# A modulated attention and gating kernel on eight cores: batch 0's keys projected in stacked form, and the start-up written out anew

## The chip, the cores and the metric

The kernel runs on all 8 cores of one Trainium2 chip. Each core takes 64 of the 512 queries of each of 8 batches (token `core + 8n`), and all keys. The metric is the device time of the slowest core in microseconds (us), the median of several runs.

## What is computed

```python
h = layernorm(x) * (1 + ca) + sa                    # ca, sa: modulation of each batch
c_kv  = h @ W_dkv.T                                 # 64 wide
q_lat = einsum(h @ W_dq.T @ W_uq.T, k_eff)          # 16 heads of 8
attn  = softmax(causal(q_lat @ c_kv.T / sqrt(8)))
x = x + ga * (attn @ c_kv @ v_eff)
h = layernorm(x) * (1 + cb) + sb
for b in 0..7:                                      # gates run over the batches
    c = sigmoid(h[b]@wf.T + c@uf.T + bf) * c + sigmoid(h[b]@wi.T + c@ui.T + bi) * tanh(h[b]@wc.T + c@uc.T + bc)
x = x + gb * tanh(h @ wo.T + c @ uo.T + bo)
```

## The kernel before

Weights are folded first: `WQ3`, `WK` and `WV` come from five small products (`set_mm`) and the copies between them, so that queries, keys and values are one projection each of the normalised rows `hT`. The query weights are repeated three times side by side (96 columns for a group of four heads), since each score is a product over 96 rows: high, low and high part of the keys against high, high and low part of the queries.

Each batch goes through the same steps. VectorE takes the row statistics (`stats1`), GpSimd the inverse root (`power`) and the normalised rows (`normalise`: a subtraction and a multiplication), TensorE turns them (`turn`), ScalarE applies the modulation (`modulate`). TensorE projects `keys`, `values` and `queries`. Keys and queries are split in two parts, ScalarE copying the high one (`high_keys`, `high_queries`), VectorE subtracting for the low one (`low_keys`, `low_queries`). The stacked form of the keys, 96 rows for each of four groups, is made by memory: `keys_out` writes both parts to a scratch tensor in HBM, three loads of `keys_in` bring them back. GpSimd stacks the queries (`stack_queries`). Then come eight `row_scores` products, each of which VectorE reduces to a row maximum (`reduce`); the maxima are turned, split and sent as two more rows of the stacked queries (`turn_maxima`, `copy_maxima`, `low_maxima`, `maxima_in`). At last five `scores` products with an exponential each (`exp`), and the weighted sums of the values (`weigh`).

Five in-order queues work beside each other, tied by semaphores. Their order is written out by hand in slots `s` from -4 to 7. Slot `s` holds turn, keys, values and queries of batch `s+4`, row scores of batch `s+2`, turned maxima of batch `s+1`, scores of batch `s`, weighted sums of batch `s-1`; `stats1` and `normalise` run one batch further on. Slots -4 to -1 are the start-up, in which not all of this is there, and `keep_clock_early` puts products on TensorE whose result nobody reads. After slot -4 VectorE makes the rest of the modulation, `residual_gates` and `masks`, after slot -3 TensorE spreads the gates over 128 rows with 32 products. The end (`last_step`) is written out too.

In the rows below L750 is the helper `mm`, which issues every product, and so its row is told by its tiles.

## Time and profile before

| | |
|---|---|
| median of 3 runs | 135.21 us (135.12 to 135.77) |
| profiled execution, its own time | 134.67 us |
| its span on the slowest core (core 7) | 132.8 us |
| spans of the eight cores | 130.6 to 132.8 us |
| busy on that core | PE 86%, DVE 65%, ACT 46%, POOL 38% |

PE is TensorE's products, PEld its weight loads, DVE is VectorE, ACT ScalarE, POOL GpSimd, SPq the queue of SyncE that issues most transfers. Times of the trace count from the start of the span. The views used are the page, the list of cores, the timeline (instructions in order of time), groups of instructions of one shape, and a table of stretches.

### The profile page before, as it was taken

The page shows a single profiled execution, that of the slowest core. Times are in us where ns is not written, and L with a number is a line of the kernel's source. Part 1 is how long each engine was busy: PE and PEld are TensorE (multiplying, and loading weights), DVE is VectorE, ACT ScalarE, POOL GpSimd, SP SyncE. Part 2 cuts the span into 40 slices and gives each one's busy share as a digit, 9 for nine tenths or more (in the row PEclk, how much of TensorE's full clock was granted, in tenths as well). Part 3 has the DMA queues.
Part 4 walks back from the last instruction along what each step waited for, and adds up shares of the span by engine and source line. Part 5 has one row for each costly group of instructions (what it writes and reads, how often), then busy time and mean ns, then how long its engine had stood idle before and what let it go on. Part 6 is the DMA issues. An engine that isn't in the chain of part 4 may idle for free.

```text
span 132.8 us, 3270 instructions; the slowest of 8 cores (130.6 to 132.8 us)
## 1 busy us (share of the span) xinstructions
PE 114.8 (86%) x1210; PEld 90.6 (68%) x1210; DVE 86.8 (65%) x337; ACT 60.7 (46%) x132; POOL 50.2 (38%) x47
## 2 busy tenths in 40 slices
PE   6668888599987889899799799989999996999950
PEld 2147475396756659589479579878789795998630
DVE  6737629516899696985986995795956434075533
ACT  2200253244333775855956756544462734643230
POOL 8395265590866638494494070220000001010100
PEclk9999999958999999999999999999999999999995
DMA  3995028985976795644734354090000000000002
GB/s 78 222 318 194 2 87 222 230 252 133 251 202 140 236 221 177 149 97 158 174 65 160 114 128 162 9 230 10 0 2 5 2 10 0 0 5 0 5 0 81
DMA packets 8145, 15.04 MB, mean 113 GB/s; under 512 B 896, under 2 KB 1600, under 8 KB 8128
## 3 DMA queue, kind: packets, MB, share of 16 engines
q1 hardware_dynamic: 7552, 13.27, 36.3%
q10 hardware_dynamic: 576, 1.55, 4.6%
q8 instruction: 10, 0.16, 0.5%
q14 instruction: 7, 0.06, 0.1%
HBM read 10.30 MB, written 4.46 MB: 111 GB/s over the span
## 4 chain that ended last, share of the span: by engine, by line
PE 56%; DVE 22%; issue 9%; DMA 5%; ACT 4%; POOL 1%; POOLq 0%; SPq 0%; ACTq 0%; DVEq 0%
PE psM L750 20%; PE psB L750 12%; PE psY L750 8%; PE psA L750 7%; DMA W<-w 5%; DVE psA L548 4%; PE psG L750 2%; PE psG L897 2%; DVE xn L627 2%; ACT hT L351 2%; DVE stat L520 2%; DVE Qn L537 2%; PE psM L760 2%; DVE gsign L635 1%; PE psG L859 1%
## 5 line engine op out<-in xcount | busy, mean ns | idle before, releaser
L548 DVE CUSTOM_DVE_ANT_0 psA<-psA,causal_a 128x256 f32<-128x256 f32 x64 | 35.4, 568 | 17.6 <-PE psA L750 17.1
L391 ACT ACTIVATE P<-psB 128x512 f32<-128x512 f32 x40 | 23.8, 596 | 19.0 <-PE psB L750 18.9
L750 PE MATMUL psA<-Kst,Qst 96*128 96x256 f32 x64 | 26.3, 433 | 2.6 <-DVE bm L548 2.5
L750 PE MATMUL psB<-Qst,Kst 98*128 98x256 f32 (+3 forms) x128 | 24.4, 303 | 0.0
L750 PEld LDWEIGHTS psB<-Qst,Kst 98*128 98x128 f32 x128 | 18.8, 192 | 2.3 <-issue 1.7
L294 POOL TENSOR_TENSOR Qst<-Qn,W 96x1024 fp32r<-96x1024 f32 x8 | 15.1, 1890 | 9.6 <-PE psB L750 6.4
L302 POOL TENSOR_TENSOR rstd<-varp,expo 128x1 f32<-128x1 f32 (+1 forms) x5 | 2.8, 568 | 40.0 <-DVE varp L594 40.0
L750 PEld LDWEIGHTS psA<-Kst,Qst 96*128 96x128 f32 x64 | 12.3, 196 | 6.0 <-DVE bm L548 5.1
L272 POOL TENSOR_TENSOR rstd<-varp,expo 128x4 f32<-128x4 f32 x8 | 8.1, 1012 | 16.7 <-DVE varp L527 16.5
L750 PE MATMUL psM<-share 128*128 128x384 bf16 (+2 forms) x46 | 13.9, 330 | 0.0
L750 PE MATMUL psY<-share 128*128 128x256 bf16 (+1 forms) x38 | 11.8, 383 | 1.0 <-POOL share L267 1.0
L750 PEld LDWEIGHTS psM<-WV,hT 128*128 128x128 f32 x64 | 8.5, 196 | 3.3 <-issue 3.1
L750 PE MATMUL psM<-hT,WQ 128*96 128x64 f32 x64 | 9.0, 299 | 1.9 <-DVE Kn L531 1.9
L750 PE MATMUL psB<-causal_b,ident_b 128*128 128x128 bf16 (+2 forms) x48 | 10.6, 248 | 0.0
L750 PE MATMUL psY<-P,Va 128*32 128x32 f32 (+3 forms) x512 | 10.6, 235 | 0.0
L750 PE MATMUL psM<-hT,WK 128*128 128x512 f32 x16 | 9.6, 683 | 1.1 <-ACT hT L351 1.1
L750 PEld LDWEIGHTS psY<-P,Va 128*32 128x32 f32 x512 | 9.7, 110 | 1.2 <-issue 0.6
L750 PE MATMUL psM<-WV,hT 128*128 128x128 f32 x64 | 8.7, 279 | 1.0 <-DVE mxl L554 1.0
L750 PEld LDWEIGHTS psM<-hT,WQ 128*96 128x96 f32 x64 | 7.7, 179 | 2.7 <-DVE Kn L531 2.7
L351 ACT ACTIVATE hT<-psM,modc 128x512 f32<-128x512 f32 x8 | 6.2, 775 | 6.5 <-PE psM L760 6.4
L548 DVE DVE_READ_ACCUMULATOR2_ANT bm<- 128x1 f32 x64 | 8.5, 133 | 0.2
L284 POOL TENSOR_TENSOR xn<-xn,rstd 128x512 f32<-128x512 f32 x7 | 7.3, 1040 | 1.0
(132 smaller groups left out, 188.2 us busy)
## 6 DMA issues: line engine op xcount, KB each, us to landing
Kst<-scratch SPq DMA_DIRECT2D x24, 256.0 KB, 4.2
scratch<-Kn SPq DMA_DIRECT2D x8, 512.0 KB, 3.8
X<-xk SPq DMA_DIRECT2D x8, 256.0 KB, 5.0
W<-w ACTq DMA_DIRECT2D x1, 768.0 KB, 10.1
W<-w ACTq DMA_DIRECT2D x1, 384.0 KB, 6.3
XO<-xo SPq DMA_DIRECT2D x1, 256.0 KB, 5.5
out<-XO SPq DMA_DIRECT2D x2, 128.0 KB, 1.8
W<-w ACTq DMA_DIRECT2D x1, 199.0 KB, 4.7
```

The lines of the kernel that those rows point to most:

```text
L272: pool.tensor_tensor(rstd[:, b % 2], varp[:, b % 2], expo[:, :], ALU.pow).then_inc(S["rstd1"], 1)
L284: pool.tensor_tensor(xn[:, j], xn[:, j], rstd[:, j].unsqueeze(2).to_broadcast([128, NT, C]), ALU.mult)\
L294: pool.tensor_tensor(Qst[b % KBUF][0:STACK].rearrange("p g (j h q) -> p (g j) h q", j=NT, h=HG), q.unsqueeze(2).to_broadcast([STACK, n, HG ...
L302: pool.tensor_tensor(rstd2[p], varp2[p], expo[p, 0:1], ALU.pow).then_inc(S["rstd2_done"], 1)
L351: act.activation(hT[:, b % 2], psM[:, 0], ACT.Identity, bias=modc[:, 0, b:b + 1], scale=modc[:, 1, b:b + 1]).then_inc(S["h_done"], 1)
L391: act.activation(P[b % 2][:, i], psB[:, (B_ITEMS * b + i) % 2], ACT.Exp, scale=SCALE)\
L520: last = dve.bn_stats(stat[:, j, t, :], X[:, b, t, :])
L537: dve.tensor_tensor(Qn[r, b % 2], psM[r, 1, 0:NG * TQ], Qn[r, b % 2].bitcast(f32), ALU.subtract)\
L548: dve.tensor_tensor_reduce(o, o, causal_a[:, 512 - n:512], 1.0, LOWEST, ALU.add, ALU.max, bm[:, b % 2, i:i + 1]).then_inc(S["a_reduced"], 1)
L627: last = dve.tensor_scalar(xn[:, 0, t], X[:, 0, t], mv[:, 0, t, 0:1], rstd[:, 0, t:t + 1], ALU.subtract, ALU.mult)
L750: return pe.matmul(o, l, r, start=start, stop=stop)
L760: last = pe.transpose(psM[:, 0, t * 128:(t + 1) * 128], xn[:, b % 2, t], ident)
```

## The change

Batch 0's keys no longer go through memory. With `WK3` (the key weights repeated as `WQ3` is) TensorE makes their stacked form directly, one product of 96 x 512 per group (`stacked_keys`); ScalarE copies it (`high_stacked`), and VectorE subtracts on the middle 32 rows (`low_stacked`). The queries of batch 0 are stacked in two halves. Slots -4 to -1 are gone, and an order written out for each engine stands in their place: row scores of batch 0, then row scores of batch 1 with the first three `scores` of batch 0 among them. Slots 0 to 7 remain, without those three.

The loads are ordered anew: ScalarE's queue issues only `w_a` and a third of the modulation weights, and SyncE's waits for `w64` before it issues the rest. Two of the four copies of the constant row of -1 move from GpSimd to a transfer. The residual gates are spread over the rows by a transfer to HBM and four back, not by 32 products. Masks, the ones of the values and three weight copies move from VectorE to ScalarE, and so does a part of the normalising of batch 1 and all of batch 3; half of batch 1 goes to VectorE.

```diff
...
             sp.dma_start(W64[:, :], w64).then_inc(S["w64_in"], 16)
-            for b in range(1, 3):
+            sp.wait_ge(S["w64_in"], 16)
+            sp.dma_start(X[:, 1], xk[1]).then_inc(x_in[1], 16)
+            sp.dma_start(X[:, 2], xk[2]).then_inc(x_in[2], 16)
+            load("w_causal")
+            load("w_mod2")
+            sp.dma_start(X[:, 3], xk[3]).then_inc(x_in[3], 16)
+            load("w_rest")
+            for b in range(4, 6):
...
+            keys_out(1)
+            keys_in(1)
+            maxima_in(0)
+            sp.wait_ge(S["ones_rows"], 1)
+            for i in range(2, KBUF):
+                sp.dma_start(Kst[i][STACK:STACK + MAX_ROWS].bitcast(f32),
+                             Kst[0][STACK:STACK + MAX_ROWS].bitcast(f32)).then_inc(S["ones_in"], 16)
+            keys_out(2)
+            sp.wait_ge(S["gate_rows"], 1)
+            sp.dma_start(scratch_gates, gate_rows[:, :]).then_inc(S["gate_out"], 16)
+            keys_in(2)
+            sp.wait_ge(S["gate_out"], 16)
+            for j in range(2):
+                for i in range(2):
+                    rows = scratch_gates.rearrange("(j k i) c -> j i k c", j=2, i=2)[j, i]
+                    sp.dma_start(gate[i * TQ:(i + 1) * TQ, j], rows.unsqueeze(0).to_broadcast([TQ, PAIRS, C]))\
+                        .then_inc(S["gate_in"], 16)
+            keys_out(3)
             for s in SLOTS:
-                if has(s + 7) and s + 7 >= 3:
-                    sp.dma_start(X[:, s + 7], xk[s + 7]).then_inc(x_in[s + 7], 16)
-                if s == -3:
+                if has(s + 6):
+                    sp.dma_start(X[:, s + 6], xk[s + 6]).then_inc(x_in[s + 6], 16)
+                if s == 0:
                     sp.dma_start(XO[:, :, :], xo).then_inc(S["xo_in"], 16)
                 if has(s + 3):
...
             ones_rows(0, 2)
             power(0)
-            pool.wait_ge(S["rstd1"], 1)
-            ones_rows(2, 4)
+            power(1)
+            stack_queries(0, 0, 2, "q_first")
+            stack_queries(0, 2, NG)
+            normalise(2)
+            stack_queries(1)
+            power(3)
+            normalise(4)
+            stack_queries(2)
...
+            def high_stacked(g):
+                act.wait_ge(S["kd_made"], g + 1)
+                act.activation(Kst[0][0:STACK, g], kd_bank(g)[0:STACK], ACT.Copy).then_inc(S["kd_high"], 1)
...
+            modulate(0)
+            masks(0, 1)
+            high_queries(0)
+            normalise_rows(0)
+            high_stacked(0)
+            modulate(1)
+            high_stacked(1)
+            high_keys(1)
+            high_stacked(2)
+            high_stacked(3)
+            masks(1, 3)
+            live_ones()
+            set_state()
+            high_queries(1)
+            copy_values(0)
+            copy_maxima(0)
+            copy_values(1)
+            modulate(2)
+            high_keys(2)
+            rows_of_gates()
+            normalise_rows(1)
+            copy_values(2)
+            high_queries(2)
+            exp(0, 0)
+            modulate(3)
+            high_keys(3)
+            exp(0, 1)
+            copy_values(3)
+            exp(0, 2)
+            high_queries(3)
...
+            def low_stacked(g):
+                r = slice(ROWS, 2 * ROWS)
+                dve.wait_ge(S["kd_high"], g + 1)
+                dve.tensor_tensor(Kst[0][r, g], kd_bank(g)[r], Kst[0][r, g].bitcast(f32), ALU.subtract)\
+                    .then_inc(S["kd_low"], 1)
...
             stats1(0)
-            dve.wait_ge(S["set_mm"], 1)
-            dve.tensor_copy(A_T[:, :], psA[:, 1, 0:C]).then_inc(S["set_v"], 1)
             dve.wait_ge(S["th_done"], 1)
             dve.scalar_tensor_tensor(out=silu[:, :], in0=th[:, :], scalar=1.0, in1=w("cT"), op0=ALU.add, op1=ALU.mult)\
                 .then_inc(S["silu_done"], 1)
-            first_rows()
-            dve.wait_ge(S["set_mm"], 3)
-            dve.tensor_copy(KE[:, :], psB[0:KVL, 0, 0:C]).then_inc(S["set_v"], 1)
-            modulation(0)
-            dve.wait_ge(S["set_mm"], 5)
-            dve.tensor_copy(WK[:, :], psB[:, 0, C:2 * C]).then_inc(S["set_v"], 1)
+            dve.wait_ge(S["set_mm"], 1)
             q = psA[:, 0, 0:C].rearrange("p (g r) -> p g r", g=NG)
             dve.tensor_copy(WQ3[:, :, :, :], q.unsqueeze(2).to_broadcast([128, NG, PARTS, ROWS]))\
                 .then_inc(S["set_v"], 1)
-            for i in range(VBUF):
-                dve.wait_ge(S["ones_set"], i + 1)
-                dve.tensor_copy(Va[i][:, 0, :, ONES_AT:ONES_AT + 1],
-                                w("live").unsqueeze(1).to_broadcast([128, UNITS, 1])).then_inc(S["ones_set"], 1)
+            first_rows()
+            modulation(0)
+            stats1(1)
+            dve.wait_ge(S["set_mm"], 5)
+            k = psB[:, 0, C:2 * C].rearrange("p (g r) -> p g r", g=NG)
+            dve.tensor_copy(WK3[:, :, :, :], k.unsqueeze(2).to_broadcast([128, NG, PARTS, ROWS]))\
+                .then_inc(S["set_v"], 1)
+            dve.tensor_copy(WK[:, :], psB[:, 0, C:2 * C]).then_inc(S["set_v"], 1)
+            row_shift(0)
+            second_rows()
+            stats1(2)
+            low_queries(0)
+            low_stacked(0)
+            low_stacked(1)
+            reduce(0, 0)
+            reduce(0, 1)
+            low_keys(1)
+            low_stacked(2)
+            reduce(0, 2)
+            reduce(0, 3)
+            low_stacked(3)
+            for i in range(4, A_ITEMS):
+                reduce(0, i)
+            low_maxima(0)
+            low_queries(1)
+            stats1(3)
+            modulation(1)
+            residual_gates()
+            row_shift(1)
+            low_keys(2)
+            reduce(1, 0)
+            reduce(1, 1)
+            reduce(1, 2)
+            low_queries(2)
+            reduce(1, 3)
+            reduce(1, 4)
+            stats1(4)
+            low_keys(3)
+            for i in range(5, A_ITEMS):
+                reduce(1, i)
+            low_queries(3)
...
-                if s == -4:
-                    modulation(1)
-                    residual_gates()
-                    masks()
...
+            def stacked_keys(g):
+                pe.wait_ge(S["h_done"], 1)
+                pe.wait_ge(S["set_v"], SET_WK)
+                pe.wait_ge(S["set_values"], SET_WV)
+                if g == NG - 1:
+                    pe.wait_ge(S["kd_low"], 1)
+                mm(kd_bank(g)[0:STACK], WK3[:, g].rearrange("p a r -> p (a r)"), hT[:, 0]).then_inc(S["kd_made"], 1)
...
             def row_scores(b, i):
                 g, half = divmod(i, 2)
+                if b == 0 and half == 0:
+                    pe.wait_ge(S["kd_low"], g + 1)
                 if i == 0:
-                    k_ready(pe, b)
-                    pe.wait_ge(S["q_stacked"], b + 1)
+                    if b > 0:
+                        k_ready(pe, b)
+                    if b > 0:
+                        pe.wait_ge(S["q_stacked"], b + 1)
+                    else:
+                        pe.wait_ge(S["q_first"], 1)
+                if b == 0 and i == 4:
+                    pe.wait_ge(S["q_stacked"], 1)
...
+            for _ in range(9):
                 keep_clock_early(512)
...
             pe.wait_ge(S["w64_in"], 16)
             mm(psA[:, 0, 0:C], W_dq, W_uqT)
             mm(psA[:, 1, 0:C], W_uqT, W_dq).then_inc(S["set_mm"], 1)
+            keep_clock_early(512)
             pe.wait_ge(S["w_a"], 16)
             mm(psB[0:KVL, 1, C:2 * C], w("W_uv"), w("W_oT")).then_inc(S["set_mm"], 1)
-            pe.wait_ge(S["set_v"], SET_A)
-            mm(psB[0:KVL, 0, 0:C], w("W_uk"), A_T[:, :]).then_inc(S["set_mm"], 1)
-            pe.wait_ge(S["set_values"], 1)
-            mm(psB[:, 1, 0:C], W_dkv, VE[:, :]).then_inc(S["set_mm"], 1)
-            def modulations(first, last):
-                for j in range(first, last):
-                    end = mm(mod[:, j], w("wmod")[:, j * C:(j + 1) * C], silu[:, :])
-                end.then_inc(S["mod_made"], 1)
+            keep_clock_early(512)
             pe.wait_ge(S["w_mod"], 16)
             pe.wait_ge(S["silu_done"], 1)
             modulations(0, 2)
-            pe.wait_ge(S["set_v"], SET_KE)
+            keep_clock_early(512)
+            pe.wait_ge(S["set_values"], SET_A)
+            mm(psB[0:KVL, 0, 0:C], w("W_uk"), A_T[:, :]).then_inc(S["set_mm"], 1)
+            keep_clock_early(512)
+            pe.wait_ge(S["set_values"], SET_VE)
+            mm(psY_all[:, 0:C], W_dkv, VE[:, :]).then_inc(S["set_mm"], 1)
+            keep_clock_early(512)
+            turn(0)
+            pe.wait_ge(S["set_values"], SET_KE)
             mm(psB[:, 0, C:2 * C], W_dkv, KE[:, :]).then_inc(S["set_mm"], 1)
-            def residual_gates():
-                pe.wait_ge(S["gcol_done"], 5)
-                pe.wait_ge(S["set_values"], 2)
-                for j in range(2):
-                    for k in range(PAIRS):
-                        for i in range(2):
-                            last = mm(psB[i * TQ:(i + 1) * TQ, j, k * C:(k + 1) * C],
-                                      gcol[:, j, 2 * k + i:2 * k + i + 1].to_broadcast([128, TQ]), ident)
-                    last.then_inc(S["gate_made"], 1)
+            for _ in range(3):
+                keep_clock_early(512)
+            queries(0)
+            stacked_keys(0)
+            turn(1)
+            stacked_keys(1)
+            keys(1)
+            row_scores(0, 0)
+            row_scores(0, 1)
+            stacked_keys(2)
+            row_scores(0, 2)
+            row_scores(0, 3)
+            stacked_keys(3)
+            pe.wait_ge(S["w_mod2"], 16)
+            pe.wait_ge(S["mod_done"], 1)
+            modulations(2, 6)
+            row_scores(0, 4)
+            row_scores(0, 5)
+            queries(1)
+            row_scores(0, 6)
+            values(0)
+            row_scores(0, 7)
+            values(1)
+            turn_maxima(0)
+            keep_clock(psA[:, 0], 512)
+            keep_clock(psA[:, 0], 512)
+            turn(2)
+            keep_clock(psA[:, 0], 512)
+            keep_clock(psA[:, 0], 512)
+            keys(2)
+            turn_gates()
+            pe.wait_ge(S["v_copied"], 2)
+            keep_clock(psA[:, 0], 512)
+            row_scores(1, 0)
+            row_scores(1, 1)
+            values(2)
+            row_scores(1, 2)
+            queries(2)
+            scores(0, 0)
+            turn(3)
+            row_scores(1, 3)
+            keep_clock_between(256)
+            keys(3)
+            row_scores(1, 4)
+            scores(0, 1)
+            row_scores(1, 5)
+            values(3)
+            row_scores(1, 6)
+            scores(0, 2)
+            row_scores(1, 7)
+            queries(3)
...
+                    if s > 0 or i > 2:
                         scores(s, i)
...
```

## Rows read from the trace of the kernel before

**Rows 1.** The page, busy time by engine: us, share of the span, instructions.

```profile
PE 114.8 (86%) x1210; PEld 90.6 (68%) x1210; DVE 86.8 (65%) x337; ACT 60.7 (46%) x132; POOL 50.2 (38%) x47
```

**Rows 2.** The page, chain that ended last, by engine.

```profile
PE 56%; DVE 22%; issue 9%; DMA 5%; ACT 4%; POOL 1%; POOLq 0%; SPq 0%; ACTq 0%; DVEq 0%
```

**Rows 3.** The list of cores: span, mean granted TensorE clock.

```profile
core 6: 130.6 us, clock 0.997
core 7: 132.8 us, clock 0.975
```

**Rows 4.** Timeline, core 7: start, duration, instruction, idle time before it and releaser.

```profile
1.02 4.45 PE L750 MATMUL psY<-share 128*128 128x512 bf16 x10 [1.02 <-POOL share L267]
...
5.26 0.87 DVE L520 BATCH_NORM_STATS2 stat<-X 128x6 f32<-128x128 f32 x4 [0.65 <-DMA X<-xk]
...
6.91 1.03 POOL L272 TENSOR_TENSOR rstd<-varp,expo 128x4 f32<-128x4 f32 x1 [2.33 <-DVE varp L527]
...
7.71 1.22 PE L750 MATMUL psA<-W 64*128 64x128 f32 x4 [2.24 <-DMA W<-w]
8.00 3.69 POOL L307 MEMSET Kst<- 2x2048 f32 x2
...
9.25 2.59 DVE L627 TENSOR_SCALAR xn<-X,mv,rstd 128x128 f32<-128x128 f32 x4
...
12.81 1.11 PE L760 MATMUL psM<-W,xn 128*128 128x128 f32 x4
```

**Rows 5.** Timeline, core 7: `keys` of batch 0 and of batch 1.

```profile
14.79 2.07 PE L750 MATMUL psM<-hT,WK 128*128 128x512 f32 x2 [0.44 <-ACT hT L351]
...
21.59 1.13 PE L750 MATMUL psM<-hT,WK 128*128 128x512 f32 x2 [0.65 <-ACT hT L351]
```

**Rows 6.** Timeline of core 4, PE: its first product of the weights.

```profile
7.41 0.71 PE L750 MATMUL psA<-W 64*128 64x128 f32 x4 [1.94 <-DMA W<-w]
```

**Rows 7.** Stretches, core 7: length, busy by engine, granted clock, DMA share, GB/s.

```profile
28.00:29.00 1.00, 1.00 (x14) 1.00 (x10) 0.00 (x0) 0.33 (x1) 1.00 (x1) 0.50 0.85 215
```

**Rows 8.** Groups of one shape, 12 to 50 us: count, busy us, mean ns, idle.

```profile
L294 POOL TENSOR_TENSOR Qst<-Qn,W 96x1024 fp32r<-96x1024 f32 x4 | 7.6, 1890 | 3.2 <-DVE Qn L537 3.2
...
L548 DVE CUSTOM_DVE_ANT_0 psA<-psA,causal_a 128x512 f32<-128x512 f32 x9 | 6.2, 694 | 1.9 <-PE psA L750 1.9
...
L548 DVE CUSTOM_DVE_ANT_0 psA<-psA,causal_a 128x256 f32<-128x256 f32 x10 | 4.3, 434 | 3.6 <-PE psA L750 3.5
...
L280 POOL TENSOR_TENSOR xn<-X,mv 128x512 f32<-128x512 f32 x4 | 4.2, 1042 | 0.0
...
L531 DVE TENSOR_TENSOR Kn<-psM,Kn 128x512 fp32r<-128x512 f32 x5 | 3.4, 682 | 2.0 <-ACT Kn L366 2.0
...
L366 ACT ACTIVATE Kn<-psM 128x512 fp32r<-128x512 f32 x5 | 3.0, 596 | 5.4 <-PE psM L750 5.4
...
L537 DVE TENSOR_TENSOR Qn<-psM,Qn 32x256 fp32r<-32x256 f32 x4 | 1.7, 422 | 3.4 <-ACT Qn L373 3.3
```

**Rows 9.** Timeline, core 7: the first row score of batches 0, 1 and 2.

```profile
30.31 0.47 PE L750 MATMUL psA<-Kst,Qst 96*128 96x256 f32 x1
...
37.83 0.35 PE L750 MATMUL psA<-Kst,Qst 96*128 96x256 f32 x1
...
46.11 0.36 PE L750 MATMUL psA<-Kst,Qst 96*128 96x256 f32 x1
```

**Rows 10.** Timeline, core 7: a small VectorE operation beside one of GpSimd.

```profile
20.39 1.89 POOL L294 TENSOR_TENSOR Qst<-Qn,W 96x1024 fp32r<-96x1024 f32 x1 [1.54 <-DVE Qn L537]
...
20.70 1.61 DVE L635 TENSOR_SCALAR gsign<-gcol 128x16 f32<-128x16 f32 x1
```

**Rows 11.** The page, transfers: count, KB each, median us from issue to landing.

```profile
Kst<-scratch SPq DMA_DIRECT2D x24, 256.0 KB, 4.2
scratch<-Kn SPq DMA_DIRECT2D x8, 512.0 KB, 3.8
X<-xk SPq DMA_DIRECT2D x8, 256.0 KB, 5.0
```

257 lines of the change are left out of this document (161 added, 96 removed).

## The prediction, made before the changed kernel was run

> **What bounds the kernel now.** I read the page's busy times first. TensorE is busy 86% of the span, VectorE 65%, and neither is full [rows 1]. The chain that ended last runs through TensorE for 56% and VectorE for 22%, with 9% of "issue" [rows 2]: two engines that hand work to each other, not one that is saturated. The change touches the start-up and, after that, only leaves three of slot 0's five score products out, so the question is when slot 0 gets going. The marks are the first row scores of batches 0, 1 and 2: 30.31, 37.83 and 46.11 us [rows 9]. The third belongs to slot 0 and to unchanged code. What comes after it costs the same in both kernels, at the same clock. The gain is by how much that 46.11 moves.
>
> The timeline shows why the first mark is late. The weights' first product starts when `w64` lands, at 7.71, with GpSimd clearing constant rows until 11.69 and VectorE's four row operations taking 2.59 us beside it, to 11.84; the first transposes are at 12.81 [rows 4]. Then batch 0's keys go out to memory and back: 3.8 us out and 4.2 in [rows 11].
>
> TensorE also starts on its lower clock level. `keys` takes 2.07 us for batch 0 and 1.13 for batch 1 [rows 5]; ten products of 512 columns before them took 0.44 each, and core 4 ran its first weight products in 0.71 us where core 7 took 1.22, both after about 2 us of idling for `w64` [rows 4, 6]. Later, at 28 to 29, core 7 was granted 0.50, which is 1.2 of 2.4 GHz [rows 7].
>
> **The change, stage by stage.** I walk the new orders with durations of the rows, on the high level first.
>
> Setup. Ahead of `w64` only one transfer of rows and about half a megabyte of weights remain. The rows land at 5.26 now [rows 4]; I take 5.7 for `w64`, 2.0 earlier (bounds 1.0, half of it, and 2.4, landing with the rows). From there to the transposes TensorE takes 5.1 us now, on the low level [rows 4]. KE's product with its wait for the first rows moves behind the transposes, about 1.3 off, and five products of 512 columns come between the others, 2.2 on at 0.44 each: 6.0 us, so transposes at 11.7. On the high level everything but the handovers takes some 0.6 of that (0.71 to 1.22), 3.8 us: transposes at 9.5. Rows of batch 0 are ready before: statistics take 1.65 from 5.26 to the root at 6.91, the root 1.03 [rows 4], and the four operations after it no longer stand beside a GpSimd memset. I give them 0.9, as the four statistics instructions took 0.87 in all [rows 4].
>
> Batch 0's first row score. Here VectorE decides. The second batch's rows are now loaded only after `w64` landed, so at 5.7 + 3.9 = 9.6 (transfers of rows took 5.0 in the median, with more queued [rows 11]; 3.9 is my guess for an emptier queue, 5.0 the other end). Statistics until 11.1, the two copies of key weights 0.85, batch 1's root at 12.1, its shift and two rows to 12.7, statistics of batch 2 until 14.2, `low_queries` 0.42 [rows 8], half of the stacking on GpSimd 0.95, half of 1.89 [rows 8]. First row score at 15.7, where it was 30.31: 14.6 us earlier. TensorE's first two stacked products, turn and keys of batch 1 fit beside that.
>
> Batch 0's row scores. VectorE owes eight reductions (four of 0.43, four of 0.69 with overlap, 4.3 us), three of the four `low_stacked` and `low_keys(1)` at 0.68 each [rows 8]: 7.0 us. A stacked group also waits in turn for its product, about 0.95, and ScalarE's copy, 0.60 [rows 8]. I walked the order with those waits and got 2.2 us of them, so the last reduction ends at 24.9. Four stacked products at 1.13 less overlap are the price for the trip through memory; that is paid here, inside 14.6 us of gain.
>
> From batch 0 to batch 1. Maxima turned and split and `low_queries(1)` at 26.4. GpSimd stacks batch 1 until 28.3 and takes batch 3's root until 29.4. VectorE meanwhile reaches the gates' small operations. Now one of 16 columns took 1.61 us, ending with the GpSimd instruction that ran beside it [rows 10]; so I let the gates wait for the root and end at 30.1. Behind them in VectorE's queue are `row_shift(1)` and `low_keys(2)`, and TensorE's `turn_gates` stands ahead of batch 1's row scores. First row score of batch 1 at 30.7, 7.1 us earlier than 37.83 [rows 9]. The bounds: 29.5 if nothing blocks the gates, 32.0 if both GpSimd instructions block two of them. The trip of batch 1's keys (out at 18.0, back by 26.5 by 3.8, 1.3 of issue and 4.2 [rows 11]) is covered by 4 us.
>
> By the Trainium skill (GPSIMD Engine Reference, Key points), GpSimd shares its SBUF interfaces with VectorE, and there is contention with instructions in a 2-port mode or with two SBUF inputs. The reductions, with one operand in PSUM, are not such. The trace agrees, by the 1.61 us.
>
> Batch 1's row scores. Now 8.28 us lie between the marks of batches 1 and 2 [rows 9]. In the new order the stretch also holds values and queries of batch 2 and three score products with exponentials. TensorE's order makes VectorE wait for `row_scores(1, 2)` behind `values(2)`, for `low_queries(2)` behind `queries(2)`, and for `row_scores(1, 4)` behind `modulate(3)` and `keys(3)`. My walk has the statistics of batch 4 end at +7.7, at 38.4, and the last `low_queries` at 41.9. What is late next is GpSimd, which holds batch 4's normalising ahead of batch 2's stacking: root 1.03, subtraction 1.04, a multiplication of the same size, stacking 1.89 [rows 4, 8], 5.0 us in one queue from 38.4. First row score of batch 2 at 43.5, against 46.11: 2.6 earlier. Most of the 7.1 is handed back. Before, this stacking had long been done.
>
> Slot 0 is paced by VectorE's reductions, statistics and splits, which stay; the three items taken out free TensorE and ScalarE. I count nothing (bounds 0 and 0.5 faster). The instructions moved to ScalarE (masks, ones, weight copies, about 3 us) run while it waits for batch 0's reductions, ahead of `high_queries(1)`; they end at 24.1 against the last reduction's 24.9, so 0.8 of cover is left, and beyond that they cost one for one.
>
> SyncE's queue: `keys_out(2)` at 31, back at 35, loads issued by 36.3, landed by 40.5, needed at 43.5. The gates' row transfer stands ahead of these loads and needs `turn_gates` at 30.4; free. The four gate transfers behind them, about 0.65 each of issue, are over by 39, when `keys_out(3)` can start anyway. Batch 3's loads, behind X and XO, land by 48.5, three us before slot 1 wants them. The constant rows, about 0.1 us of data, are needed in slot 2.
>
> **The clock.** Core 7 had its stretch on the low level around 28 us [rows 7], and core 6, with a mean of 0.997, was 2.2 us shorter [rows 3]. The slowest core is one that fell. With fewer idle stretches the setup should now run on the high level, since the idle of 2 us before `w64` shrinks to about 0.8. Later there are fewer clock-holding products: one of eight cores will fall somewhere in 20 to 40 us. Core 7's mark holds such a loss already, so I charge only 0.6, about a quarter of the 2.2, for a worse one. So 2.6 - 0.6 = 2.0 us: 134.67 becomes 132.7 for the profiled execution, and the median, 0.54 above that execution, becomes 133.2.
>
> By the Trainium skill (TensorE: Matmul & The Clock Gate, What's actually happening) the default state is throttled and activity releases it. By that page the denser start favours the fast case; no row of the kernel before shows a setup on the high level to its end.
>
> **The rivals.**
>
> Low clock throughout the start. The setup costs 2.2 us more (6.0 against 3.8). Each of four stacked products costs 2.07 - 1.13 = 0.94 more [rows 5], and half of that, with queries and turns alike, comes onto the path: 2.0. That is 4.2 us, less 0.6 already charged: 133.2 + 3.6 = 136.8. It ends slower, and decides from 2 us of loss on. For it: core 7 ran `keys` of batch 0 on the low level [rows 5]. Against: the idle before `w64` shrinks. If half of it holds, 135.
>
> No change, 135.1. The order written for batch 1's row scores loses another 2 us. Each wait ahead of the statistics of batch 4 moves GpSimd's 5.0 us chain one for one, and three engines hand over there. For it: the walk counts no semaphore latencies, of some 0.05 us, over thirty handovers. Against: the rows' durations are spaced as they were measured.
>
> A larger gain, 131.4. The walk's 2.2 us of waits among batch 0's row scores and 0.7 by the gates halve, and slot 0 gives 0.4: 133.2 - 1.8. For it: VectorE's own work from 15.7 to 38.4 is some 17 us of 22.7.
>
> That the kernel doesn't do what it says would show as the first row score staying behind a load of `Kst`; nothing in the code allows it.
>
> **How the numbers follow.** Forecast 133.2, from 132.2 to 134.5: 0.50. Larger gain, 130.8 to 132.2: 0.16. No change, 134.5 to 135.9: 0.16. Low clock, above 135.9: 0.18, of which most lies up to 136.8. The range for 8 in 10 is 130.9 to 136.0. A difference under 0.5% (0.68 us, so 134.5 to 135.9) is about what a measurement can't tell from none. Faster 0.66, same 0.16, slower 0.18.
>
> **What the new profile would show.** The first product of weights near 5.7; the first rows' four operations in about 1 us; `stacked_keys(0)` in 1.1 (high) or 2.1 us (low); row scores of batches 0, 1, 2 first at 15.7, 30.7 and 43.5; before the third mark a GpSimd queue that runs root, two normalising passes and stacking without a gap. If the third mark is bound by `low_queries(3)` or a transfer instead, that step is wrong. If the mark moves and the end doesn't, a later stage had slack that I denied. What would upset the whole is the clock.

## The result, and the profile of the changed kernel

The changed kernel takes 135.42 us in the median of 21 runs (134.82 to 146.02), the kernel before 134.71 us in 21 runs of the same series. The ratio of their times is 1.0065, with a 95% interval of 1.0044 to 1.0085: 0.7% slower, where 1.1% to 1.5% faster was forecast (133.2 us against 134.71, or against the 135.21 known then). The profiled execution took 135.28 us, with a span of 133.4 us on its slowest core.

The page of the changed kernel, as in [rows 1, 2] (busy times, tenths of the granted clock, chain by engine):

```profile
PE 116.0 (87%) x1170; PEld 88.7 (67%) x1170; DVE 87.1 (65%) x334; ACT 65.3 (49%) x151; POOL 42.4 (32%) x42
...
PEclk9955589999999757999999999999999999999999
...
PE 60%; DVE 16%; issue 9%; ACT 5%; DMA 4%; POOL 3%; POOLq 0%; SPq 0%; ACTq 0%; DVEq 0%
```

The page shows the slowest core, and its clock row has two holes, at 7 to 17 us and at 44 to 51. Not every core has the first. The spans and mean clocks of the cores (compare [rows 3]):

```profile
core 0: 131.1 us, clock 0.946
core 1: 128.5 us, clock 0.972
core 2: 133.4 us, clock 0.936
core 3: 131.0 us, clock 0.946
core 4: 132.0 us, clock 0.946
core 5: 131.6 us, clock 0.944
core 6: 127.7 us, clock 0.970
core 7: 127.6 us, clock 0.971
```

Two groups: three cores end 4 to 5 us ahead of the 132.8 of before, as far as the largest gain of the forecast and beyond, and five end at 131.0 to 133.4. The metric is the slowest core, so the gain of three is worth nothing. In this execution one half of the chip was about 1% slower than the other, but the same two groups, 127.3 to 129.9 and 130.9 to 134.5 us, stand in the fourteen executions that show no such difference. Both groups run the same instructions; they part in the first 9 us. First core 7, then core 2, TensorE's rows around the landing of `w64` (start, duration, last bracket: idle time before and its releaser):

```profile
5.37 0.71 PE L924 MATMUL psA<-W 64*128 64x128 f32 x4 [0.68 <-DMA W<-w]
6.01 0.39 PE L924 MATMUL psM<-share 128*128 128x512 bf16 x1
...
8.91 0.60 PE L936 MATMUL psM<-W,xn 128*128 128x128 f32 x4
...
14.97 0.93 PE L924 MATMUL psA<-Kst,Qst 96*128 96x256 f32 x2
```

```profile
6.59 0.71 PE L924 MATMUL psA<-W 64*128 64x128 f32 x4 [2.07 <-DMA W<-w]
7.23 0.61 PE L924 MATMUL psM<-share 128*128 128x512 bf16 x1
...
12.31 1.06 PE L936 MATMUL psM<-W,xn 128*128 128x128 f32 x4
...
20.07 0.91 PE L924 MATMUL psA<-Kst,Qst 96*128 96x256 f32 x2
```

A clock-holding product of 512 columns that stands alone is a clock gauge: 0.39 us on the high level, 0.61 to 0.63 on the low. Both cores are on the high level when `w64` lands. Core 7 idled 0.68 us for it and stays there; core 2 idled 2.07 us, runs its next such product in 0.61 and is granted 0.50 from 7.3 us on. Its transposes start 3.4 us later and its first row score 5.1 us later, though its weights landed only 1.2 us later. The other cores line up by the same idle time: 0.67 (core 1) and 0.96 (core 6) stay high, 1.18, 1.29, 1.57 and 1.78 (cores 3, 0, 5, 4) fall, and their first row scores are at 15.1 to 15.6 against 18.3 to 19.3.

The windows view of 8 to 12 us, core 7 and then core 2 (busy time of TensorE, granted clock, DMA share, GB/s):

```profile
8.00:12.00 4.00, 4.00 (x24) 1.00 0.91 201
```

```profile
8.00:12.00 4.00, 4.00 (x14) 0.50 0.87 215
```

TensorE is "busy" all the time on both, and gets through 24 records on one and 14 on the other. That column doesn't show the loss; the clock and the counts do.

The marks of [rows 9], by the timelines of the changed kernel (us):

| | before, core 7 | forecast | after, core 7 | after, core 2 |
|---|---|---|---|---|
| first row score, batch 0 | 30.31 | 15.7 | 14.97 | 20.07 |
| batch 1 | 37.83 | 30.7 | 27.88 | 33.01 |
| batch 2 (slot 0) | 46.11 | 43.5 | 40.56 | 45.69 |
| maxima of batch 1 turned | 47.02 | | 41.34 | 46.47 |
| maxima of batch 2 turned | 55.78 | | 50.67 | 56.45 |
| end of span | 132.8 | | 127.6 | 133.4 |

Read downwards, the table holds the whole account. From the turned maxima of batch 2 to the end it is 77.0, 76.9 and 77.0 us: nothing happens there. Between the first and the third mark both cores of after take 25.6 us: the two don't differ there either. What is left is the setup, 5.1 us between the cores, and slot 0, between the two turned maxima: 8.76 us before, 9.33 on core 7, 9.98 on core 2. So the slowest core comes to the turned maxima of batch 1 with 0.55 us in hand and to those of batch 2 with 0.67 us lost. Ahead of slot 0 stands GpSimd's queue, here on core 7:

```profile
35.41 1.01 POOL L339 TENSOR_TENSOR rstd<-varp,expo 128x4 f32<-128x4 f32 x1 [7.70 <-DVE varp L659]
36.39 1.04 POOL L346 TENSOR_TENSOR xn<-X,mv 128x512 f32<-128x512 f32 x1
37.58 1.04 POOL L350 TENSOR_TENSOR xn<-xn,rstd 128x512 f32<-128x512 f32 x1
38.57 3.74 POOL L361 TENSOR_TENSOR Qst<-Qn,W 96x1024 fp32r<-96x1024 f32 x2
```

These are the 5.0 us of root, two passes and stacking in one queue that the forecast named, from 35.41 to 40.46. TensorE has little to do meanwhile, and every core of after is granted 0.50 for some 7 us from there on, core 7 from 38 us, core 2 from 45:

```profile
44.00:46.00 2.00, 0.76 (x5) 0.70 1.01 379
46.00:48.00 2.00, 2.00 (x6) 0.50 0.35 128
48.00:50.00 2.00, 2.00 (x7) 0.50 1.00 256
```

(the windows view of core 2, TensorE alone). That is the clock under which slot 0 takes 9.1 to 10.0 us over the eight cores; that the clock is the reason is put to the test by e5 below. Before, core 7 had 1.00 there, and its gap of that kind stood at 28 us, in the setup [rows 7].

The account in one line, slowest core against slowest core: -0.42 (third mark) - 0.13 (from there to the turned maxima of batch 1, 0.78 against 0.91) + 1.22 (slot 0) - 0.07 (the rest) = 0.6, which is 133.4 - 132.8.

### The profile page after: what moved, and what is told of

It is laid out like the page before. It is cut to its first block, busy times and chain, and to the rows that moved or that the text cites. A ratio compares the mean times of both kernels' runs of the same rounds, so it can differ in the third digit from the quotient of the medians.

```text
span 133.4 us, 3212 instructions; the slowest of 8 cores (127.6 to 133.4 us)
## 1 busy us (share of the span) xinstructions
PE 116.0 (87%) x1170; PEld 88.7 (67%) x1170; DVE 87.1 (65%) x334; ACT 65.3 (49%) x151; POOL 42.4 (32%) x42
## 4 chain that ended last, share of the span: by engine, by line
PE 60%; DVE 16%; issue 9%; ACT 5%; DMA 4%; POOL 3%; POOLq 0%; SPq 0%; ACTq 0%; DVEq 0%
PE psM L924 21%; PE psB L924 13%; PE psA L924 8%; PE psY L924 8%; DMA W<-w 4%; DVE psA L697 3%; PE psG L924 3%; PE psG L1102 2%; ACT hT L426 2%; PE psM L936 2%; DVE stat L652 1%; PE psM L1007 1%; DVE Kst L669 1%; PE psG L1064 1%; DVE uu L758 1%
## 5 line engine op out<-in xcount | busy, mean ns | idle before, releaser
L924 PE MATMUL psA<-Kst,Qst 96*128 96x256 f32 x64 | 28.2, 466 | 4.0 <-DVE bm L697 2.7
L924 PE MATMUL psM<-share 128*128 128x384 bf16 (+2 forms) x63 | 21.9, 399 | 1.0 <-POOL share L334 1.0
L361 POOL TENSOR_TENSOR Qst<-Qn,W 96x1024 fp32r<-96x1024 f32 (+1 forms) x9 | 15.2, 1700 | 18.6 <-DVE Qn L684 12.2
L924 PEld LDWEIGHTS psA<-Kst,Qst 96*128 96x128 f32 x64 | 12.7, 204 | 8.8 <-DVE bm L697 5.0
L339 POOL TENSOR_TENSOR rstd<-varp,expo 128x4 f32<-128x4 f32 x8 | 8.1, 1012 | 15.3 <-DVE varp L659 15.0
L924 PEld LDWEIGHTS psM<-share 128*128 128x128 bf16 x63 | 6.9, 114 | 6.6 <-issue 4.4
L924 PE MATMUL psM<-hT,WK 128*128 128x512 f32 x14 | 8.5, 692 | 1.0 <-ACT hT L426 1.0
L924 PEld LDWEIGHTS psM<-hT,WQ 128*96 128x96 f32 x64 | 8.5, 191 | 0.6 <-issue 0.3
L652 DVE BATCH_NORM_STATS2 stat<-X 128x6 f32<-128x128 f32 x32 | 6.9, 279 | 1.3 <-DMA X<-xk 1.3
L924 PEld LDWEIGHTS psM<-WV,hT 128*128 128x128 f32 x48 | 7.0, 214 | 0.6 <-issue 0.4
L924 PE MATMUL psM<-WV,hT 128*128 128x128 f32 x48 | 7.3, 302 | 0.0
```

Source lines behind the costliest of these rows:

```text
L339: pool.tensor_tensor(rstd[:, b % 2], varp[:, b % 2], expo[:, :], ALU.pow).then_inc(S["rstd1"], 1)
L361: pool.tensor_tensor(Qst[b % KBUF][0:STACK, first:last].rearrange("p g (j h q) -> p (g j) h q", j=NT, h=HG), q.unsqueeze(2).to_broadcast([ ...
L652: last = dve.bn_stats(stat[:, j, t, :], X[:, b, t, :])
L924: return pe.matmul(o, l, r, start=start, stop=stop)
```

## The experiments

The first theory: what eats the gain is TensorE's clock in the setup, lost while it idles for `w64`, which lands between 5.3 and 6.8 us depending on the core. The rival: the late landing itself costs, through VectorE's and GpSimd's queues, and the clock only goes with it. All runs are compared with the kernel before on the same chip.

**Thirteen products ahead of the weights instead of nine** (e1_hold_13). They end at 5.3 to 6.8, and TensorE idles 0.6 us for `w64` at most.

```diff
-            for _ in range(9):
+            for _ in range(13):
                 keep_clock_early(512)
```

> The changed kernel with 13 clock-holding products of 512 columns ahead of the weights' first product, where it has 9. In its profile TensorE idled 0.7 us there on core 7 (which then kept the high level in the setup and ended at 127.6) and 1.2 to 2.1 us on the cores that stood at 0.50 from about 7.5 us on (131 to 133.4). Theory, the idle before w64 drops the clock: no core falls in the setup, the first row score of batch 0 is at 15.5 to 16.5 on all cores, of batch 2 at 41 to 42, the slowest core at 128 to 130, the time 130.5 to 132.5, against 135.4 for the changed kernel. Rival, the fall is chance or comes from something later in the setup: some cores still fall, time 135 to 136. Rival, it is the late landing of w64 and not the clock that costs: no gain, first row score of batch 0 still 18 to 20 on the cores where it lands late.

Measured: 131.83 us (131.14 to 132.02) against 134.56, ratio 0.9793 (0.9752 to 0.9835). The eight spans lie between 127.8 and 129.7. First row scores of batch 0 are at 15.4 to 16.4, of batch 2 at 41.0 to 42.0, on all cores. On core 6 `w64` landed as late as on core 2 of the changed kernel, at 6.6 us:

```profile
6.65 0.71 PE L924 MATMUL psA<-W 64*128 64x128 f32 x4 [0.26 <-DMA W<-w]
7.29 0.39 PE L924 MATMUL psM<-share 128*128 128x512 bf16 x1
```

It stayed on the high level, and its first row score came at 16.26 us where core 2 of the changed kernel had 20.07. So the late landing itself isn't what costs, and the change plus four products beats both kernels. Core 2 shows something new:

```profile
6.12 0.63 PE L924 MATMUL psM<-share 128*128 128x512 bf16 x1
6.69 0.84 PE L924 MATMUL psA<-W 64*128 64x128 f32 x4
```

```profile
8.00:12.00 4.00, 4.00 (x24) 1.00 0.87 218
```

Here `w64` was there at 5.3 us, when SyncE went on, and the products held the weights back until 6.69. The last of the 13 still took 0.63 us: the clock is low from the first product on and rises while they run, on this core only after 6.7, on core 7 of the same run at 3.9 us. The three latest first row scores of e1, 16.3 to 16.4 on cores 1, 2 and 5, are on the cores whose products ended last. So the four products have a price, up to 1.4 us where the weights land early and the clock rises late. In the profiled execution of the changed kernel it rose at 3.9 to 4.4 us on six cores and behind the products on cores 1 and 4, in time for the weights' products on all. In the kernel before only core 2 rose within its ten products, at 3.9; on the others the last took 0.63 at 4.84. That explains the pair of rows that the forecast left unexplained, 1.22 and 0.71 us for the same weight products [rows 4, 6]: it is whether the clock was high when they ran. On cores 3, 4 and 5 it had risen behind the products; core 2, which had risen at 3.9, took 1.22 again after 2.59 us of idling.

**Four products instead of nine** (e2_hold_4). The same dial the other way, in a single execution.

> The changed kernel with 4 such products instead of 9, so that TensorE idles about 3 us for w64. Theory: every core runs the setup on the low level, none ends below 130, the bimodal spans (127.6 and 131 to 133) become one group, the slowest hardly changes (133 to 134). Rival, chance: still some cores near 128.

Measured: 135.72 us, spans 131.9 to 133.7, one group. TensorE idled 2.6 to 3.5 us for `w64` on all cores, and this is core 7:

```profile
1.03 1.89 PE L924 MATMUL psM<-share 128*128 128x512 bf16 x4 [1.03 <-POOL share L334]
6.10 1.22 PE L924 MATMUL psA<-W 64*128 64x128 f32 x4 [3.19 <-DMA W<-w]
7.25 0.61 PE L924 MATMUL psM<-share 128*128 128x512 bf16 x1
```

The weights landed at 5.5 to 6.4, within the 5.3 to 6.6 of e1, and the first row score came at 19.5 to 20.2, some 4 us later. Again the landing isn't what costs. Beside it a warning: the windows view grants this core 1.00 from 4 to 16 us, at durations of the low level. The record of the clock is silent until it first changes, and reads 1.00 there. The durations decide.

With this the changed kernel has a second way into a low setup: nine products can end before the clock has risen at all. The trace of e3 below, whose setup is that of the changed kernel, has it on four of eight cores. Core 2 there:

```profile
1.03 4.02 PE L924 MATMUL psM<-share 128*128 128x512 bf16 x9 [1.03 <-POOL share L334]
5.68 1.22 PE L924 MATMUL psA<-W 64*128 64x128 f32 x4 [0.63 <-DMA W<-w]
```

It idled only 0.63 us and was on the low level all the same; its first row score came at 19.7 us. Cores 3, 4 and 5 of that run idled 0.74 to 1.04 us and had theirs at 20.0 to 20.8. In the changed kernel itself no profiled core was like that, but in 15 of its 21 executions the slowest core has a span of 132.9 to 134.0 us at a mean clock of 0.971 to 0.984, the pair that the cores of e2 show (131.9 to 133.7 at 0.963 to 0.984) and not that of core 2 in the profiled execution (133.4 at 0.936). By that, the low clock of the slowest core was more often one that hadn't risen in time than one that was lost by idling; without their traces this stays an inference. Thirteen products mend both, and e1 doesn't tell the two apart.

**Sixteen products in the kernel before** (b1_hold_16). If the clock of the setup is worth so much, the old order should gain from it too.

```diff
-            for _ in range(10):
+            for _ in range(16):
                 keep_clock_early(512)
```

> The kernel before with 16 clock-holding products ahead of w64 where it has 10 (w64 lands at 7.2 to 8.7 there). Theory: its setup too runs on the high level, keys of batch 0 in 1.1 instead of 2.07 us, first transposes hardly earlier (VectorE's first rows bind at 11.8), so 1 to 1.5 us faster than the kernel before, 133.2 to 133.8. Rival, the clock is no matter in the setup: same time.

Measured: 134.10 us (133.68 to 134.91) against 134.56, ratio 0.9994 (0.9960 to 1.0028). No gain. All cores rose within the 16 products, at 3.9 to 6.5, but the transposes stayed at 12.3 to 13.0. On core 2 (TensorE, windows view):

```profile
10.00:12.00 2.00, 0.40 (x5) 1.00 0.81 284
12.00:14.00 2.00, 1.35 (x9) 0.81 0.25 95
```

In the old order TensorE waits here for VectorE's first rows and KE beside GpSimd's clearing, does 0.40 us of work in two, and the clock is gone for the keys that follow; all eight cores fall between 10 and 14 us. So products ahead of the weights alone give the old order nothing, and with the change they give 2%. The old order with its clock held through the whole setup, by products inside it too, wasn't run.

**Without the eight products inside the setup** (e8_no_between). e1 without the five products between the weights' products and the three ahead of `queries(0)`.

> The kernel of the run e1_hold_13 (the changed kernel with 13 instead of 9 products of 512 columns ahead of the weights' products) without the eight clock-holding products that stand inside the setup: the five between the weights' products, first transposes and KE's product, and the three ahead of queries(0). They are 8 x 0.22 us on the high level (a product of 512 columns), 1.8 us of TensorE's time. Theory (what decides the clock is the idle time before the weights land, and the products inside the setup only cost): all cores stay on the high level, the first row score of batch 0 comes 0.3 to 1.3 us earlier than 15.4 to 16.4, and the time is 131.0 to 131.8 against 131.83. Rival (they hold the clock while TensorE waits for VectorE's rows and splits): some cores fall to 0.50 between 8 and 16 us, their first row score comes at 18 to 20, and the time is 134.5 to 136.

Measured: 132.38 us (131.28 to 132.71) against 134.57, ratio 0.9835 (0.9789 to 0.9881). Between theory and rival. On five cores the first row score comes 8.8 to 9.0 us behind the weights' first product, where core 2 of e1 took 9.7; three fell for one stretch and took 9.8 to 10.3. On core 3 the transposes at 9.27 waited 0.76 us for VectorE, and TensorE idled 0.46 us more for ScalarE's `hT` and 0.45 us ahead of the next transposes:

```profile
10.00:12.00 2.00, 1.54 (x11) 1.00 0.84 156
12.00:14.00 2.00, 1.55 (x3) 0.52 0.84 257
```

Theory's gain and rival's loss both come, on different cores, and the intervals of e8 and e1 overlap: no gain is shown. In the traces these eight products cost most cores some 0.7 us and keep three from falling. Which three doesn't follow the landing alone: core 5, whose weights' products began first (5.70), fell, and core 4, where they began last (6.68), didn't.

**All loads at once** (e6_loads_at_once). e1 without SyncE's wait for `w64`, with 17 products.

```diff
-            sp.wait_ge(S["w64_in"], 16)
             sp.dma_start(X[:, 1], xk[1]).then_inc(x_in[1], 16)
```

> The kernel with held clock (13 products) with one part of the change undone: SyncE no longer waits for w64 before it issues the rows of batch 1 and all that follows, so more is in flight beside w64; 17 products instead of 13 cover a later landing. If the loads' order is worth what was forecast (2.0 us on w64): w64 lands near 7.5, every mark moves by 1 to 1.5 us, time 132.8 to 133.3 against 131.83. If TensorE's order and VectorE's set the start instead: under 0.5 us.

Measured: 132.81 us (132.16 to 133.45) against 134.82, ratio 0.9831 (0.9773 to 0.9890), 1.0 us over e1 in the medians and 0.5 by the ratios. `w64` landed at 5.5 to 7.4 instead of 5.3 to 6.6, in the median of the cores 0.8 us later, where the forecast put 2.0 on the order of the loads. But the weights' products began at 6.6 to 7.8, on seven of the eight cores right behind the 17 products: on core 3 `w64` was there at 6.0 and they began at 7.75. First row scores of batch 2 are at 41.8 to 44.6 instead of 41.0 to 42.0. So the run mixes a later landing with four more products, and as the two intervals overlap as well, no price of the order of the loads is shown.

**Batch 2's stacking ahead of batch 4's normalising** (e3_stack_first), in the changed kernel with its nine products: the test of GpSimd's queue.

```diff
             power(3)
-            normalise(4)
             stack_queries(2)
+            normalise(4)
```

> The changed kernel with GpSimd's batch 2 stacking ahead of batch 4's normalising. Theory that GpSimd's queue (root, two passes, stacking, 5 us) sets the first row score of batch 2: it comes right behind the transposes of batch 4, about 1.3 us earlier than now relative to them (40.56 becomes 39.3 on a core on the high level), and the clock's fall at 39 to 45 us gets shorter; time 134 to 135 with the setup's clock unmended. Rival, VectorE's last low_queries or the transposes of batch 4 hold it anyway: under 0.3 us.

Measured: 134.92 us (133.87 to 143.57) against 134.56, ratio 1.0028 (0.9988 to 1.0068): the time is still that of the cores whose setup is low. Core 0 kept its clock in this run, and shows the effect. GpSimd:

```profile
31.71 1.89 POOL L361 TENSOR_TENSOR Qst<-Qn,W 96x1024 fp32r<-96x1024 f32 x1 [3.78 <-DVE Qn L684]
35.63 1.01 POOL L339 TENSOR_TENSOR rstd<-varp,expo 128x4 f32<-128x4 f32 x1 [2.02 <-DVE varp L659]
...
37.80 1.04 POOL L350 TENSOR_TENSOR xn<-xn,rstd 128x512 f32<-128x512 f32 x1
```

TensorE:

```profile
38.89 1.11 PE L936 MATMUL psM<-W,xn 128*128 128x128 f32 x4 [0.59 <-POOL xn L350]
39.66 0.99 PE L924 MATMUL psA<-Kst,Qst 96*128 96x256 f32 x2
```

Batch 2's queries are stacked at 31.7, seven us earlier, while GpSimd stood idle, and the first row score of batch 2 follows the turn of batch 4 by 0.77 us, where it waited 1.89 in the changed kernel (38.67 and 40.56). The mark gains about 1.1 us, no more, because the turn ahead of it still waits for the normalising, which is in the same queue. The queue is confirmed as the bound of this mark; in the time no gain is shown.

**Both together** (e4_hold_stack: e1 and e3).

> Both edits at once: 13 clock-holding products ahead of w64 and batch 2's stacking ahead of batch 4's normalising. Alone the first gave 131.83 and first row scores of batch 2 at 41.0 to 42.0; the second made the stretch from the transposes of batch 4 to that row score 0.8 instead of 1.9 us long. Theory, the two are separate waits and add up: first row score of batch 2 at 40.0 to 41.0, time 130.7 to 131.3. Rival, the clock takes it back in slot 0, where TensorE falls to the low level at 39 to 46 us on every core: time 131.5 to 132.

Measured: 131.53 us (130.19 to 134.03) against 134.82, ratio 0.9717 (0.9657 to 0.9777); once more on another chip (e12_again_e4, below) 131.50 (130.56 to 133.09) against 134.39, 0.9758 (0.9727 to 0.9788). The mark of batch 2 is at 39.5 to 40.5. Against e1 that is 0.3 us in the medians and 0.5 to 1.0 by the ratios, and the intervals overlap: the 1.1 us of the mark aren't shown to arrive. The hole of the changed kernel is still there, with all cores but 3 and 7 at 0.50 for 3 to 7 us between 39 and 48, and in e12 all eight.

**Products in slot 0 as well** (e5_hold_slot0: e4 with four clock-holding products ahead of slot 0 and two in it).

> As the run before, with six more clock-holding products of 512 columns at the place where TensorE idles ahead of slot 0: one before the last row score of batch 1, three after the queries of batch 3, two after the transposes of batch 4. Theory, the idle there drops the clock in slot 0: no core falls at 39 to 46 us, the stretch between the turned maxima of batches 1 and 2 shrinks from 8.9 to 10.0 us to about 8.5, and the cores differ less; 0.6 to 1.2 us faster than the run before. Rival, products in TensorE's queue cost what they hold: same or slower.

Measured: 131.41 to 141.35 us in six executions, 133.56 in the median, 133.45 in the profiled one; there is no interval for it. The quickest is level with the median of e4, so whether these six products cost time stays open. For slot 0 the profile settles something: the granted clock is 1.00 on all cores up to 50 us, and cores 0, 2 and 3 take 8.6 to 8.8 us between the turned maxima, as core 7 did before. With the clock held, the loss of slot 0 is gone where nothing else is waited for. But cores 1, 4 and 7 take 10.1 to 10.7, and on core 1:

```profile
49.68 0.47 PE L924 MATMUL psB<-Qst,Kst 98*128 98x256 f32 x2 [1.10 <-issue]
...
51.20 1.01 PE L924 MATMUL psA<-Kst,Qst 96*128 96x256 f32 x2 [0.97 <-DMA Kst<-scratch]
```

A new wait: slot 1 wants batch 3's keys, and the low level follows, 0.50 to 0.69 in the stretches from 50 to 56. The forecast had these keys landed by 48.5, three us ahead of need. SyncE sends them out at 37.1 and issues their load only at 43.6.

**Keys ahead of the other loads** (e7_keys_first), **maxima rows ahead of the keys** (e9_maxima_first from e5, e10_maxima_only from e4). SyncE's queue in slot 0 has X, XO, keys, maxima rows in this order. e7 puts the keys first:

```diff
             for s in SLOTS:
+                if s == 0:
+                    keys_in(3)
                 if has(s + 6):
...
-                if has(s + 3):
+                if s > 0 and has(s + 3):
```

> The kernel of the run e5_hold_slot0 (13 products of 512 columns ahead of the weights' products, batch 2's stacking ahead of batch 4's normalising, and six more clock-holding products ahead of and in slot 0) with one change: in SyncE's queue of slot 0 the load of batch 3's keys is issued ahead of the loads of rows of X and XO, right behind the trip of those keys out to memory. There keys_out(3) was issued at 37.1 us and keys_in(3) only at 43.6 on core 1; slot 1 then waited 1.1 us for Kst and core 1 fell to 0.50 of its clock from 50 to 56. Theory (the faster slot 0 runs into the transfer, and the wait costs the clock): the keys are issued 3 to 5 us earlier, no core waits for Kst in slot 1, none falls at 50 to 56, all eight spans lie between 126 and 129, and the time is 130.0 to 131.5 against 133.56. Rival (the fall at 50 to 56 comes from GpSimd's and VectorE's handovers of slot 1, and the transfer was only the last of several): one or two cores still fall there, with another wait named in front, and the time stays at 132.5 to 134. A second rival: the loads of X and XO now come late and slot 1's first product of rows waits for them; 132 or more, with X named in the wait.

Measured: 134.51 us (133.71 to 135.26) against 134.57, ratio 0.9999 (0.9965 to 1.0034). Theory and first rival both missed, and of the second only its time came: VectorE's statistics, which read X, wait for no transfer in slot 1 on cores 0, 2, 6 and 7. SyncE on core 2 (start and duration of an issue):

```profile
37.13 0.39 SPq L273 DMA_DIRECT2D scratch<-Kn  x1
44.11 1.26 SPq L283 DMA_DIRECT2D Kst<-scratch  x3
45.41 0.43 SPq L319 DMA_DIRECT2D X<-xk  x1
...
46.36 0.71 SPq L294 DMA_DIRECT2D Qst<-mxh  x1
```

The load isn't held back by what stands ahead of it in the queue, but by the trip out, 7.0 us here and 4.5 to 7.0 over the cores. And now the two rows of maxima, 4 KB each, are issued behind 1.3 MB. TensorE:

```profile
51.52 0.76 PE L926 MATMUL psB<-Qst,Kst 98*128 98x256 f32 x2 [2.93 <-issue]
```

By the Trainium skill (DMA: Bandwidth & Descriptors, Queues, rings and completion order) each DMA engine takes the descriptors of a ring in order. Slot 1's score products start 3.7 us after the 8 KB were issued, which fits that but doesn't show it: on core 4 of e5, with only the keys' 768 KB just ahead of them, it was 4.2 us. What is shown is the later issue, 46.4 us here and 44.1 to 45.9 in e5.

e9 and e10 send the rows first:

```diff
                     sp.dma_start(XO[:, :, :], xo).then_inc(S["xo_in"], 16)
+                    maxima_in(1)
...
-                if has(s + 1):
+                if s > 0 and has(s + 1):
                     maxima_in(s + 1)
```

> The kernel of the run e5_hold_slot0 with one change in SyncE's queue of slot 0: the two transfers of batch 1's maxima rows (4 KB each, Qst<-mxh and Qst<-mxl) are issued ahead of the three loads of batch 3's keys (256 KB each) instead of behind them. In e7_keys_first, where the loads of keys, X and XO all stood ahead of them, they were issued at 46.4 us on core 2, and TensorE idled 2.93 us ahead of slot 1's score products; in e5_hold_slot0 they were issued at 44.9 and TensorE idled 0.57 to 2.15 us in the same place (core 4: 2.15). The maxima themselves are ready at about 42.5. Theory (slot 1's score products wait for these 8 KB, which queue in SyncE behind the trip of batch 3's keys and in the DMA rings behind 768 KB): issued at 42.5, they land by 45; the idle ahead of slot 1's first score products goes to under 0.3 us on every core, fewer cores fall to 0.50 of the clock at 48 to 56, and the time is 130.0 to 131.5 against 133.56. Rival (the score products wait for ScalarE's exponentials or VectorE instead): the idle stays at 0.6 to 2.2 us with the rows long there, and the time stays at 132.5 to 134.

> The kernel of the run e4_hold_stack (13 products ahead of the weights' products, batch 2's stacking ahead of batch 4's normalising, slot 0 without added products) with the same reordering of SyncE's queue: batch 1's maxima rows ahead of batch 3's keys. There TensorE idled 0.27 to 1.56 us ahead of slot 1's first score products (core 1: 1.56, core 4: 0.84). Theory: this idle goes, 0.5 to 1.0 us on the slowest cores, and with it some of the falls to 0.50 at 48 to 56: 130.5 to 131.3 against 131.53. Rival (in this kernel the idle is filled by the next wait, and the falls at 39 to 48 stay, for which nothing is done here): 131.3 to 132.0.

Measured: e9 133.61 us (132.84 to 134.51) against 134.44, ratio 0.9929 (0.9894 to 0.9964); e10 134.08 (133.29 to 134.94) against the same, 0.9965 (0.9934 to 0.9997), 2.5 us slower than e4. e9 has e5's six products as well and isn't slower for it. The idle time ahead of the score products went, as the theory said, and came back behind them, larger. Core 7 of e10:

```profile
48.77 0.29 PE L925 MATMUL psB<-Qst,Kst 98*128 98x256 f32 x1
...
52.60 1.01 PE L925 MATMUL psA<-Kst,Qst 96*128 96x256 f32 x2 [3.48 <-DMA Kst<-scratch]
```

Seven of eight cores wait 1.0 to 3.5 us for `Kst` in e10, all eight 1.7 to 2.4 in e9. The second row waits for VectorE and is issued at 42.6 to 43.6, and the keys behind it at 43.3 to 44.3, in the median of the cores 1.1 us later than in e4. Two small transfers that were late by up to 1.6 us had hidden a large one that was nearly late. The 1.1 us don't account for all of the 3.5; what else holds the keys up wasn't isolated.

**X and XO behind everything** (e11_loads_last), and e4 again beside it.

```diff
-                if has(s + 6):
+                if s > 0 and has(s + 6):
                     sp.dma_start(X[:, s + 6], xk[s + 6]).then_inc(x_in[s + 6], 16)
-                if s == 0:
-                    sp.dma_start(XO[:, :, :], xo).then_inc(S["xo_in"], 16)
...
                     keys_out(s + 4)
+                if s == 0:
+                    sp.dma_start(X[:, 6], xk[6]).then_inc(x_in[6], 16)
+                    sp.dma_start(XO[:, :, :], xo).then_inc(S["xo_in"], 16)
```

> The kernel of the run e4_hold_stack with one change in SyncE's queue of slot 0: the loads of X[6] and XO (256 KB each) are issued last, behind batch 3's keys, batch 1's maxima rows and the trip of batch 4's keys; the order of keys before maxima rows stays. In e4_hold_stack they were issued at 37.2 to 37.7, beside batch 3's keys on their way out to memory (issued 36.8, load issued 42.8 on core 2). In e10_maxima_only the maxima rows stood ahead of the keys, and every core but one waited 1.0 to 3.5 us for Kst in slot 1; in e7_keys_first they stood behind X and XO, and TensorE idled 2.93 us for the rows on core 2. Theory (both transfers are late by the trip out, so what runs beside it decides): without X and XO the trip out takes 4.5 us instead of 6.0, keys and rows are issued 1.5 us earlier, no core idles over 0.5 us ahead of slot 1's score products or its row scores, 130.3 to 131.3. Rival (the trip out is long beside the four gate transfers alone, as in e7_keys_first, where it took 4.5 to 7.0 us): keys_in(3) stays at 43, idle stays, 131.3 to 134.

> The kernel of the run e4_hold_stack once more, unchanged, beside e11_loads_last: how far its time repeats. There it took 131.53 us with 125.8 to 129.1 us by core, and idled 0.3 to 1.6 us ahead of slot 1's score products. If 131.53 stands for this kernel, 131.0 to 132.2; if the order of two transfers in slot 0 decides by chance which core falls to 0.50 at 48 to 56, 132.2 to 134.5.

Measured: e11 131.13 us (130.51 to 133.43), e12 131.50 (130.56 to 133.09), both against 134.39; ratios 0.9734 (0.9703 to 0.9765) and 0.9758 (0.9727 to 0.9788). e4's time repeats, so the 2.5 us of e10 are its reordering and not chance. Between e11 and e4 the intervals overlap: no difference is shown. The trip out took 4.1 to 6.9 us in e11 and 5.5 to 6.6 in e12 (5.2 and 6.1 in the median of the cores), so by these two runs X and XO are about 0.9 us of it and not the most; one core in each still idled about 1 us ahead of slot 1's score products (0.94 and 1.25). What makes the trip long wasn't isolated; the four gate transfers run beside it in all these kernels, and a kernel without them wasn't tried.

## Why the prediction was wrong

**The step that failed** is the sentence "With fewer idle stretches the setup should now run on the high level, since the idle of 2 us before `w64` shrinks to about 0.8", and with it the 0.6 us charged for the clock. On three cores of the profiled execution it came true, with idle times of 0.67 to 0.96 us; five ran their setup on the low level. `w64` was taken to land at 5.7 for all; it landed at 5.3 to 6.8, and the median of eight cores doesn't matter where the metric is the slowest. Ten products had become nine, which ended at 4.5 to 5.1 us, and the latest landing but one left 2.1 us of idle. The step also took the high level for given once the idle is short: on four cores of e3 the nine products ended before the clock had risen, at idle times of 0.63 to 1.04 us. The charge should have been the loss of the slowest core, 5.1 us on the first mark in the profiled execution. e1 puts four products in and comes to 131.83. That is near the 131.4 of the rival "a larger gain", but not by its reasons: slot 0 gives nothing there, it takes 8.9 to 10.0 us.

**The rival "low clock throughout the start"** was the case that came, at 0.18. It said 136.8. Its price was 4.2 us on the first row score, to 19.9, and core 2 had 20.07. So close a hit has some luck in it: `w64` landed 0.9 us later there than assumed, and the rest of the way took 0.7 less. What the rival had too high came from the next step. By its number, 135.42 us lies in the band of the rival "no change", which had named another mechanism, 2 us more in batch 1's row scores. That stretch took 12.7 us for 12.8, so the number is right there by chance.

**From batch 0 to batch 1**, forecast 15.0 us, measured 12.9 on every core that I compare (27.88 - 14.97, 33.01 - 20.07). The step let GpSimd's root hold the gates' small operations. It doesn't, as core 7 shows; GpSimd, then VectorE:

```profile
24.71 1.89 POOL L361 TENSOR_TENSOR Qst<-Qn,W 96x1024 fp32r<-96x1024 f32 x1 [5.78 <-DVE Qn L684]
26.71 1.01 POOL L339 TENSOR_TENSOR rstd<-varp,expo 128x4 f32<-128x4 f32 x1
```

```profile
25.99 0.64 DVE L659 TENSOR_SCALAR varp<-mv 128x4 f32<-128x4 f32 x1
...
27.02 0.17 DVE L791 TENSOR_SCALAR gsign<-gcol 128x16 f32<-128x16 f32 x1
```

The operation beside the stacking took 0.64 us and ended with it, as the 1.61 of [rows 10] did. The seven beside the root (128x4 elements) took 0.15 to 0.17 each. The row of before had a stacking of 96x1024 beside it, and the step carried its price over to an instruction of another size. Even the bound for "nothing blocks the gates", 29.5 or 13.8 us for the stretch, was 0.9 too high. That is the first part of the stretch: from the first mark to the last reduction of batch 0 it was 9.2 us forecast and 8.3 measured, so the waits walked there were too long, and the other 1.2 of the 2.1 us lie behind the reductions. One sum of this step is off without harm: batch 1's keys, out at 18.0, are back at 27.3 by its own terms and not at 26.5.

**From batch 1 to batch 2**, forecast 12.8, measured 12.7. GpSimd's queue of 5.0 us is what bounds the mark, as e3 shows by the 1.1 us that it moves. That step was right, and with it "most of the gain is handed back": from 15.3 us at the first mark (core 7) to 5.6 at the third.

**Slot 0 for nothing** was wrong. "What comes after it costs the same in both kernels, at the same clock" missed that a longer wait for GpSimd ahead of slot 0 costs the clock in it. Sizes: 0.6 us on core 7, 1.2 on core 2, and none where e5 holds the clock and nothing else is waited for. From the turned maxima of batch 2 on the sentence holds to 0.1 us.

**The sum with the measured terms.** The low-clock rival stood at 136.8 - 0.5 = 136.3 for the profiled execution. Less 2.1 (from batch 0 to batch 1), less 0.1 (the third stretch), plus 1.2 (slot 0) and plus 0.2 (first mark): 135.5. It took 135.28.

**Batch 0's first row score** was 14.97 for 15.7 on core 7. The parts hold: the first rows' four operations take 1.11 us where they took 2.59, the weights' part from `w64` to the transposes 3.5 us for 3.8 forecast on the high level and 5.7 for 6.0 on the low (core 2). The last reduction of batch 0 ended at 23.2 for 24.9, and ScalarE's moved work was done by 21.3, with 1.9 us of cover instead of 0.8.

**Batch 3's keys** "three us before slot 1 wants them" was wrong as well, by the trip out: 4.5 to 7.0 us where 3.8 was read from [rows 11]. In the changed kernel nothing waits for it; it shows as a wait once slot 0 gets fast (e5, core 1).

## What to carry to other kernels

Where a kernel's time is that of its slowest core, a step that hangs on when a transfer lands has to be worked out for the latest landing among the cores, and with the clock that this core will have, not the one whose trace is at hand. Ahead of such a transfer, put enough clock-holding work to cover the latest landing and the latest rise of the clock: four products of 0.43 us here turned 0.7% slower into 2.1% faster, though they hold some cores' weights back. Read the level from the durations of products of one shape, as the record of the clock can say 1.00 on a core that is low. And a wait that is shortened by reordering one queue should be weighed together with the next transfer of that queue, which it may have hidden.

## What the runs showed of the hardware

- TensorE starts on its low level in each of the cores looked at: 0.43 us between products of 512 columns at first, 0.22 later. The rise came between 3.9 and after 6.7 us, at another moment on each core of the same run. By the Trainium skill (TensorE: Matmul & The Clock Gate, What's actually happening) the default state is the throttled one and activity releases it; the trace agrees, with these pitches.
- Once risen, idle times of 0.67 to 0.96 us ahead of the weights' products left the clock high on three cores, 1.18 to 2.07 us were followed by its loss on five, and then the low level stayed until 14.4 to 17.5 us, though the windows view shows TensorE busy from 8 us on. Where it hadn't risen in nine products, idle times of 0.63 to 1.04 us found it low (four cores of e3).
- The granted clock in the record reads 1.00 until its first change, whatever the products take (e2: 1.22 us for four that take 0.71 on the high level).
- A root of GpSimd on 128x4 elements (1.01 us) left VectorE's small operations at 0.15 to 0.17 us each; a stacking on 96x1024 held one for 0.64.
- Batch 3's keys, 512 KB out to memory beside four gate transfers, took 4.1 us (e11, core 6) to 7.8 us (e5, core 7) from issue to the issue of their load.
